# Two key tiles per value product, and expert tiles of 256 entries with streamed up-weights

### What does this kernel compute?

```python
def attention(x):                                   # (16, 512, 256)
    q, k, v = heads(x @ Wq.T + bq), heads(x @ Wk.T + bk), heads(x @ Wv.T + bv)
    scores = q @ k.T * D ** -0.5                    # two corner entries set to -1e9
    return merge(softmax(scores) @ v) @ Wo.T

def experts(x):
    gates = sinkhorn((x @ router_w.T + router_b) / max(temperature, 0.1), iters=3)
    vals, idx = top_k(gates, 2)
    vals = vals / (sum(vals) + 1e-8)
    y = [(relu(x @ wg[e]) * (x @ wp[e])) @ wo[e] for e in range(8)]
    return x + sum over the two chosen e of vals * y[e]

x = x + attention(layernorm(x))
x = x + experts(layernorm(x))
```

### Which lines change?

Attention: the weights of a whole group of four heads are kept (four key tiles rather than a ring of two), and the values of two key tiles are multiplied in one go, in unit 10 of the group and in unit 2 of the next. Expert stage: a tile has 256 entries, there are 71 of them, the hidden values are computed already turned (weights stationary, tokens moving), so their transposes go. Up-weights are streamed for each tile into a ring of two; down-weights are loaded in 16 parts during attention. The table is computed on all partitions as two further routing steps and turned into rows by TensorE. Gathers and adds still take 128 rows each.

```diff
-        prob = sb("prob", [P, 2, GH, N], F32)
+        prob = sb("prob", [P, TT, GH, N], F32)
...
-    RING = 5
+    RING, WEIGHTS, METAS = 4, 2, 8
+    LOOPS = TILES // METAS - 1
...
-            def weigh_values(b, g, t):
-                pe.wait_ge(exp_done, b * UNITS + g * STEP + GH * (t + 1))
-                if t == 0:
+            def weigh_values(b, g, pair):
+                pe.wait_ge(exp_done, b * UNITS + g * STEP + 2 * GH * (pair + 1))
+                if pair == 0:
                     wait(pe, o_read, b * GROUPS + g)
...
+                for t in (2 * pair, 2 * pair + 1):
+                    for j in range(GH):
+                        last = mm(pv[32 * j:32 * j + 32, :], vau[:, t, GH * g + j, :], prob[:, t, j, :],
+                                  t == 0, t == TT - 1)
                 last.then_inc(pv_part, 1)
...
                         if s == 2 and do3:
-                            weigh_values(b3, g3, TT - 1)
-                        if s in (6, 10, 14) and do2:
-                            weigh_values(b2, g2, (s - 6) // 4)
+                            weigh_values(b3, g3, 1)
+                        if s == 10 and do2:
+                            weigh_values(b2, g2, 0)
...
+            def up(i, r, which, o, half, full, read):
+                wait(pe, read, 2 * i + half - 1)
+                for f in range(2 * half, 2 * half + 2):
+                    for k in range(KT):
+                        last = nc.tensor.matmul(o[half][:, f % 2 * TILE:(f % 2 + 1) * TILE],
+                                                wup[:, r % WEIGHTS, which, k, f * P:(f + 1) * P],
+                                                tinT[:, r % 2, k, :], start=k == 0, stop=k == KT - 1)
+                last.then_inc(full, 1)
+
+            def down(i, r, expert):
+                pe.wait_ge(h_set, 2 * i + 2)
+                wait(pe, y_read, i)
+                for h in range(HT):
+                    for f in range(FT):
+                        last = nc.tensor.matmul(psum_y[:, h, :], hid[:, r % 2, f, h * P:(h + 1) * P],
+                                                wos[:, bass.ds(expert * FT + f, 1), :], start=f == 0, stop=f == FT - 1)
+                last.then_inc(y_full, 1)
...
+            def tile(i, r, rounds, first=False, nothing_in=False):
+                if not first:
+                    earlier = expert_of(i - 1)
                 pe.wait_ge(tinT_read, i + 1)
+                pe.wait_ge(up_loaded[r % WEIGHTS], 16 * 2 * (uses(r, rounds, WEIGHTS) + 1))
+                up(i, r, 0, psum_g, 0, g_full, g_read)
+                up(i, r, 1, psum_p, 0, p_full, h_set)
+                if not nothing_in:
+                    turn_in(i + 1, r + 1, rounds)
+                if not first:
+                    down(i - 1, r - 1, earlier)
+                up(i, r, 0, psum_g, 1, g_full, g_read)
+                up(i, r, 1, psum_p, 1, p_full, h_set)
...
             def tile(i, r, rounds, first=False, nothing_in=False):
+                if not first:
+                    add(i - 1, r - 1, 0)
                 if not nothing_in:
-                    gather(i + AHEAD, (r + AHEAD) % RING, rounds + (r + AHEAD) // RING)
+                    gather(i + 1 + AHEAD, r + 1 + AHEAD, rounds)
                 if not first:
-                    add(i - 1, (r - 1) % RING)
+                    add(i - 1, r - 1, 1)
...
+            def load_up(i, r):
+
+                wait_apart(sp, p_full, 2 * (i - (WEIGHTS - 1)))
+                expert = sp.value_load(tabu[0:1, 0, bass.ds(i, 1)], min_val=0, max_val=NE - 1)
+                for which, w in enumerate((wg, wp)):
+                    sp.dma_start(wup[:, r % WEIGHTS, which, :, :],
+                                 w.rearrange("n (k p) f -> p (n k) f", p=P)[:, bass.ds(expert * KT, KT), :])\
+                        .then_inc(up_loaded[r % WEIGHTS], 16)
...
-            for r in range(RING):
+            for r in range(METAS):
                 load_meta(r, r)
-            with sp.Fori(1, NT // RING) as j:
-                for r in range(RING):
-                    load_meta(j * RING + r, r)
+            for r in range(METAS):
+                load_up(r, r)
+            with sp.Fori(1, LOOPS + 1) as j:
+                for r in range(METAS):
+                    load_meta(j * METAS + r, r)
+                    load_up(j * METAS + r, r)
```

More of the change, by code:

```diff
@@ L65 @@
     ("pe", "ranks", 0), ("dve", "positions", 0)]
-ROUTE_EVACS = {"col_turn": "dve", "col_spread": "dve", "col_sums": "act", "ranks": "dve"}
+TABLE_STEPS = [("dve", "table", 0), ("pe", "table_rows", 0)]
+ROUTE_EVACS = {"col_turn": "dve", "col_spread": "dve", "col_sums": "act", "ranks": "dve", "table_rows": "dve"}
+EXPERTS, TOP, TILE = 8, 2, 256
+ENTRIES = TOP * BATCHES * 512
+TILES = (ENTRIES + EXPERTS * (TILE - 1)) // TILE
+LAST_GROUP = len(ROUTE_GROUPS) - 1
 def present(b, who):
@@ L87, in route_places @@
         u = max(UNITS_A_BATCH * (first + count + 1) + 13, free)
-        for eng, name, it in ROUTE_STEPS:
+        for eng, name, it in ROUTE_STEPS + (TABLE_STEPS if n == LAST_GROUP else []):
             while eng == "pe" and not bank_free(u):
@@ L156, in build @@
     J = BATCH_TILES
-    TOP = 2
     GT = 4 * TT
[L159 to L162, removed]
-    RING = 5
+    HT = TILE // P
+    REGION = B * N + TILE
+    BEYOND = TILES - ENTRIES // TILE + 1
+    MOST = B * N // TILE
+    IOTAS = 8
+    RING, WEIGHTS, METAS = 4, 2, 8
+    LOOPS = TILES // METAS - 1
     FT = FF // P
-    assert NT % RING == 0 and B == BATCHES and UNITS == UNITS_A_BATCH
+    assert NE == EXPERTS and ENTRIES == TOP * B * N and TILES <= P
+    assert B == BATCHES and UNITS == UNITS_A_BATCH
     assert out.shape[0] == B * N + P
@@ L256, in build @@
         regoff = sb("regoff", [P, NE], F32)
[L257 to L266, removed]
+        steps_of = sb("steps_of", [P, MOST], F32)
+        tile_no = sb("tile_no", [P, 1], F32)
+        tile_at = sb("tile_at", [P, 1], F32)
+        held = sb("held", [P, NE], F32)
+        reached_tile = sb("reached_tile", [P, NE, MOST], F32)
+        tiles_of = sb("tiles_of", [P, NE], F32)
+        tiles_to = sb("tiles_to", [P, NE], F32)
+        base_of = sb("base_of", [P, NE + 1], F32)
+        base_gap = sb("base_gap", [P, NE], F32)
+        over = sb("over", [P, NE], F32)
+        tile_col = sb("tile_col", [P, 2], F32)
+        tabu = sb("tabu", [1, 2, P], U32)
         padu = sb("padu", [1, NE], U32)
@@ L344, in build @@
         entry_placed = sem("entry_placed")
-        up_loaded = sem("up_loaded")
+        up_loaded = [sem(f"up_loaded{r}") for r in range(WEIGHTS)]
         down_loaded = sem("down_loaded")
-        meta_loaded = [sem(f"meta_loaded{r}") for r in range(RING)]
+        meta_loaded = [sem(f"meta_loaded{r}") for r in range(METAS)]
         tin_loaded = [sem(f"tin_loaded{r}") for r in range(RING)]
@@ L388, in slots_before, with uses @@
             return sum(TOP * group_of(i)[2] for i in range(n))
+        def uses(r, rounds, ring):
+            return rounds * (METAS // ring) + r // ring
         def wait_job(eng, key):
@@ L504, in route @@
                     last = mm(o[:, nt * NE:2 * nt * NE], ones[:, :], chosen[:, 0:nt, :])
+                elif name == "table_rows":
+                    pe.wait_ge(tile_col_set, 1)
+                    for row in range(2):
+                        last = mm(o[0:1, row * P:(row + 1) * P], tile_col[:, row:row + 1], ident[:, :])
                 last.then_inc(job_full[bank], 1)
@@ L528, in score_keys @@
                 mm(s2[:, u % 2, :], kst[0:SROWS, h, t * P:(t + 1) * P], qst[0:SROWS, h, :]).then_inc(s2_full, 1)
-            def weigh_values(b, g, t):
-                pe.wait_ge(exp_done, b * UNITS + g * STEP + GH * (t + 1))
-                if t == 0:
+            def weigh_values(b, g, pair):
+                pe.wait_ge(exp_done, b * UNITS + g * STEP + 2 * GH * (pair + 1))
+                if pair == 0:
                     wait(pe, o_read, b * GROUPS + g)
[L535 to L539, removed]
+                if g == 0:
+                    wait_emptied(pe, ("v_proj", pair, b))
+                for t in (2 * pair, 2 * pair + 1):
+                    for j in range(GH):
+                        last = mm(pv[32 * j:32 * j + 32, :], vau[:, t, GH * g + j, :], prob[:, t, j, :],
+                                  t == 0, t == TT - 1)
                 last.then_inc(pv_part, 1)
@@ L598, in turn_in @@
                 wait(pe, tinT_read, i)
-                for e in range(KT):
-                    last = nc.tensor.transpose(tile_t[:, e * P:(e + 1) * P], tin[:, r, e * P:(e + 1) * P], ident[:, :])
+                for k in range(KT):
+                    for h in range(HT):
+                        last = nc.tensor.transpose(psum_t[:, k, h * P:(h + 1) * P], tin[:, r % RING, h, k * P:(k + 1) * P],
+                                                   ident[:, :])
                 last.then_inc(tinT_full, 1)
-            def up(i, w, o, expert, full, read):
```

(200 more changed lines are left out.)

100 lines of the change are left out of this document (37 added, 63 removed).

### What did one profiled run look like?

How to read it: one execution, slowest core, us unless ns; L and a number is a source line. 1 busy time by engine, 2 the same in 40 slices (tenths; PEclk the granted TensorE clock), 3 DMA queues, 4 the chain that set the end, 5 groups by cost and what they waited for, 6 DMA issues and landing times.

```text
span 2182.6 us, 32972 instructions
## 1 busy us (share of the span) xinstructions
PE 1979.8 (91%) x9452; PEld 1042.9 (48%) x9453; DVE 1138.0 (52%) x2348; ACT 922.9 (42%) x1744; POOL 796.8 (37%) x948
## 2 busy tenths in 40 slices
PE   5999999999999999999999532799999999999997
PEld 3344444444444444444444222466666666666664
DVE  5777777678677678777777224122222222222221
ACT  2666666566666566665656410111111112112111
POOL 2223232222444124542324433344444444444443
PEclk7999999999999999999999865899999999999999
DMA  3222222222222222222212003222222322322222
GB/s 91 72 75 83 91 77 81 70 82 78 63 91 83 68 75 75 93 68 89 71 63 73 30 1 97 35 44 45 47 43 44 48 44 43 46 46 43 45 47 34
DMA packets 160043, 135.93 MB, mean 62 GB/s; under 512 B 45928, under 2 KB 151520, under 8 KB 159936
## 3 DMA queue, kind: packets, MB, share of 16 engines
q1 hardware_dynamic: 129120, 98.66, 14.4%
q0 software_dynamic: 30016, 35.55, 10.3%
q10 hardware_dynamic: 800, 0.39, 0.1%
HBM read 48.39 MB, written 34.88 MB: 38 GB/s over the span
## 4 chain that ended last, share of the span: by engine, by line
PE 81%; ACT 6%; DVE 4%; issue 4%; POOL 3%; DMA 1%; SPq 0%; ACTq 0%; DVEq 0%; POOLq 0%
PE s L607 22%; PE s L400 17%; PE misc L400 14%; PE s L622 11%; PE pv L400 10%; PE s L615 3%; ACT prob L762 2%; POOL slots_scratch L1259 2%; PE s L600 1%; PE misc L452 1%; ACT o L660 1%; DVE mx L1046 1%; PE misc L456 1%; ACT qk L691 1%; PE misc L428 1%
## 5 line engine op out<-in xcount | busy, mean ns | idle before, releaser
L1046 DVE TENSOR_REDUCE mx<-s 128x1 f32<-128x512 f32 x1024 | 680.4, 685 | 292.7 <-PE s L400 280.2
L762 ACT ACTIVATE prob<-s 128x512 f32<-128x512 f32 x1024 | 595.9, 601 | 451.2 <-PE s L400 450.0
L400 PE MATMUL s<-stacks 101*128 101x512 bf16 (+1 forms) x2048 | 602.3, 385 | 42.5 <-ACT prob L762 15.8
L1333 POOL DMA_INDIRECT out<-prob,meta x135 | 213.8, 1584 | 413.3 <-DVE prob L1165 396.5
L826 ACT ACTIVATE xc<-s 128x512 f32<-128x512 f32 x135 | 80.6, 597 | 668.7 <-PE s L607 668.7
L400 PEld LDWEIGHTS s<-stacks 101*128 101x128 bf16 (+1 forms) x2048 | 190.0, 100 | 296.1 <-ACT prob L762 87.6
L1172 DVE TENSOR_TENSOR xc<-xc,s 128x512 f32<-128x512 f32 x135 | 92.8, 687 | 453.2 <-PE s L607 453.2
L400 PE MATMUL pv<-prob,vau 128*32 128x512 f32 x2048 | 274.1, 607 | 0.0
L607 PE MATMUL s<-wgs,attc 128*128 x540 | 258.0, 600 | 1.9 <-DVE attc L1158 1.6
L622 PE MATMUL s<-stacks,attc 128*128 x1080 | 255.6, 379 | 0.8 <-ACT attc L660 0.8
L607 PE MATMUL s<-wps,attc 128*128 x540 | 254.1, 593 | 0.0
(11 more groups left out here) (173 smaller groups left out, 1881.5 us busy)
## 6 DMA issues: line engine op xcount, KB each, us to landing
stacks<-parts SPq DMA_DIRECT2D x762, 64.0 KB, 2.6
xin<-in_L_attn_x SPq DMA_DIRECT2D x16, 512.0 KB, 4.2
xres<-in_L_attn_x SPq DMA_DIRECT2D x16, 512.0 KB, 4.0
xn_scratch<-xn SPq DMA_DIRECT2D x16, 512.0 KB, 3.0
out<-xres SPq DMA_DIRECT2D x16, 512.0 KB, 4.1
wgs<-in_L_ffn_wg SPq DMA_DIRECT2D x16, 256.0 KB, 2.7
wps<-in_L_ffn_wp SPq DMA_DIRECT2D x16, 256.0 KB, 2.9
stacks<-in_L_ffn_wo SPq DMA_DIRECT2D x1, 4096.0 KB, 15.4
```

The lines of the kernel that those rows point to most:

```text
L400: return nc.tensor.matmul(o, l, r, start=start, stop=stop)
L762: nc.scalar.activation(prob[:, t % 2, u % GH, :], s2[:, u % 2, :], ACT.Exp).then_inc(exp_done, 1)
L1046: nc.vector.tensor_reduce(mx[:, g % 2, s % TT, s // TT:s // TT + 1], s1[:, s1_bank(g * STEP + s), :], AX_X, ALU.max)\
L1333: nc.gpsimd.indirect_dma_start(out, bass.IndirectOffsetOnAxis(ap=meta[:, r, 0:1], axis=0), ysb[:, r, :], None, compute_op=ALU.add).then_in ...
```

### How fast was the old version?

| from the profile | us |
|---|---|
| the profiled execution, its span | 2184.31, 2182.6 |
| attention (68 to 1296): span, TensorE busy, VectorE, ScalarE | 1228, 1127, 873, 750 |
| last routing and scatters (1296 to 1370): TensorE busy | 15.5 of 74 |
| expert tiles (1560 to 2183): TensorE busy | 610 of 623 |
| granted clock in attention, in the expert tiles | 0.97, 0.99 |
| index load, gather, add: median from issue to landing (1440 to 2170) | 1.7, 2.8, 3.8 |
| first five index loads, issued one after the other at 1369.40 | 5.18 |
| share of the 16 DMA engines, expert tiles | 0.29 |

### What was expected?

The prediction took TensorE to bound both attention and the expert stage; its terms summed as 13 + 18 - 6 - 5 = 20 us less, 2166 us, range 2135 to 2215.

### Faster or slower?

New time over old: 1.014, so slower.

The changed kernel took 2218.62 us (median of four runs, 2213.28 to 2222.22) against 2188.11 us: 1.014 times as long, 95% interval 1.0111 to 1.017. It is 30 us slower, where 20 us less was forecast.

| stretch | before, us | after, us | difference |
|---|---|---|---|
| start to the store of the last batch's normalized rows | 1319.5 | 1334.4 | +14.9 |
| to the first index load (pads, last scatters) | 49.9 | 53.8 | +3.9 |
| to the first up product | 6.9 | 15.8 | +9.0 |
| to the end of the last product | 794.9 | 788.7 | -6.1 |
| to the end (last adds) | 11.5 | 18.7 | +7.2 |

A forecast was written before the change was run, and what follows sets the result against it.

The forecast's parts named there:

- attention 13 us less: Attention, value products: entries into four column groups halve from 256 to 128, at 0.10 us each, 13 us less.
- expert tiles 18 less: Expert stage on TensorE: 71 tiles of 256 take 768 us against 786 us for 135 of 128, 18 us less.
- first tile 6 more: Expert stage start: first weights issued behind eight index loads of about 1 us each, first product about 6 us later.
- end 5 more: Kernel end: the last tile has two adds, one after the other, about 5 us added.
- the way to the other side: Expert stage: queued index load and two stretched serial adds make TensorE wait, 71 us more, about 2237 us; slower: chance 0.24.
- the step that set the streaming at no cost: Expert stage: 1 MB of weights a tile should land in 4 to 8 us, under the ring's 10.8 us.
- priced at 786 us: Expert stage before the change: 135 tiles of 128 entries at 5.82 us from one start to the next, 786 us.

### Why was the prediction wrong?

The forecast's terms against the same stretches of the two traces: attention 13 us less, measured 14.9 more; expert tiles 18 less, measured 6.1 less; first tile 6 more, measured 9.0; end 5 more, measured 7.2; and 3.9 us before the first index load that the forecast did not have.

**The main cause: the index loads stood behind the streamed weights.** The forecast took 18 us off the expert stage by pricing TensorE alone, 10.8 us for each of 71 tiles, and kept the late index load only as the way to the other side, 1 us in every tile, 71 us in all. The price of a tile was exact: 10.80 us, and 769.4 us for the whole stage once nothing held it up, against 768 us forecast. What failed is the step that set the streaming at no cost because 1 MB lands in less than 10.8 us. It does, as two halves in 3.8 and 5.1 us; but SyncE issues in the order of its program, so the index load of tile 8, the first to reuse one of the eight index buffers, had to wait behind weights that themselves waited for TensorE to free one of their two buffers, and GpSimd stood 8.60 us until it could gather that tile's rows. That wait falls between the two adds of one tile. The adds with their gathers take about as long as TensorE's tile (further adds began 11.3 and 11.7 us apart), so, as I read it, the lead of the gathers, once lost, was not won back: TensorE waited for rows ten times, 14.8 us together, and the kernel ended 18.7 us after the last product. With the index loads issued two tiles earlier, and every weight still streamed, the kernel took 2197.56 us instead of 2218.62, without a wait for rows after the first tile and with 15.5 us behind the last product; with 69 of 71 weight loads left out, it took 2199.45. So about 20 of the 30 us hang on the order of the loads, and the traffic itself costs nothing that these runs can tell apart. An index load landed in a median of 1.8 us without the weights' traffic, 3.9 us behind the weights in the changed kernel and 4.9 us with the loads issued earlier: the later landing did no harm there, the late issue did. The Trainium skill, "DMA: Bandwidth & Descriptors", section "Queues, rings and completion order", says that descriptors are consumed in ring order on each DMA engine. These landings fit that, and no run here separates it from a mere sharing of the DMA engines.

**Attention: the saving was real, and it became waits.** As a miss of the forecast this weighs as much as the index loads: 13 us less were forecast for multiplying the values of two key tiles at once, and it cost about 9. The 13 us, from one switch into the column groups less per pair, were right as a saving of TensorE: a pair takes 1.86 us from start to start, two single steps 0.99 us each, so 0.12 us less for each of 128 pairs, 15 us. The Trainium skill, "TensorEngine Tiling (Array Packing)", section "Key Properties", says that changing the tiling mode drains TensorE. The trace shows that a change costs, those 0.12 us for one way in and out, and not what they consist of. The step that failed is that a saving on the busiest engine shortens the stage. With pairs TensorE waits longer at its scores, for the exponentials (23.8 us instead of 14.7) and for the maxima (11.8 instead of 3.5); that eight value products in one place leave the units between too thin is my reading of it. With the single steps put back and nothing else, the kernel took 2209.23 us: by the medians the pairs cost about 9 us instead of saving 13, and in the two traces the end of attention comes 7.9 us earlier without them. Plain batches took the same, 71.3 and 71.4 us; the loss is in batches with routing steps. In one of them, 3.3 us longer with pairs, TensorE also ran at 1.2 GHz for some 6.7 us instead of 3.5, by my estimate half of that loss.

**The first tile and the last one: mechanism right.** The forecast was 6 us for weights behind eight index loads, and 9.0 us were measured: the index loads were issued over 9 us, and TensorE then stood 7.8 us waiting for the weights. The forecast for two adds in a row at the end was 5 us, and 7.2 us were measured; with the index loads earlier the end was 15.5 us against 11.5 before, so 4.0 us are the two adds and the rest is the late index load again.

**Not seen: what else went through the queue of loads.** The forecast put the moved stores at nothing. The store of 2048 entries of 8 bytes, doubled in size and moved to the end of the first batch, took 7.8 us to land, and the stacks that the second batch starts with came after it. The store among the DMA issues after (KB, median us to landing), then TensorE's timeline after:

```profile
slots_scratch<-padrow SPq DMA_DIRECT2D x1, 16.0 KB, 7.8
```

```profile
91.69 1.04 PE L415 MATMUL s<-stacks 98*128 98x512 bf16 x2 [6.08 <-DMA stacks<-parts]
92.51 1.06 PE L415 MATMUL misc<-xc,wqT 128*128 128x256 f32 x2
93.37 1.06 PE L415 MATMUL s<-stacks 98*128 98x512 bf16 x2
```

From 80 to 95 us the packets of the queue took 91% of the 16 DMA engines' time, against 38% before. TensorE waited 6.08 us and then ran at half its clock for some 6 us (two score products started 0.85 us before the next step instead of 0.44; the granted clock was 0.50 from 92 to 97 us, the level of 1.2 GHz, and 0.93 over the batch instead of 1.00). The batch took 73.7 us instead of 66.65. With this store moved and the first weights loaded early the wait was 2.4 us, the batch took 70.1 us and the kernel 2209.73; with the single value steps as well the batch was back at 66.65 us, the two stores of zeros that had moved with it still in place. So moving the store alone gave back about half of these 7 us in the trace, and the rest went with the pairs. With twice as many pad entries the first index load came 3.9 us later, which was not tried alone.

With the three remedies together, earlier index loads, single value steps and these placements, the kernel took 2175.96 us, 14 us under the kernel before. Its expert stage alone, from the first up product to the end of the last product, was 24.4 us shorter than before (770.5 instead of 794.9): the larger tiles are worth more there than the 18 us forecast, as the stage before was priced at 786 us. The first tile, the end and the stores take part of it back.

### What carries over to other kernels?

Before streaming weights through an in-order queue, list every small load behind them and ask which wait of the large one it inherits; a prefetch is only as early as the instruction in front of it. A saving on the busiest engine is worth what the units around it can use: if it gathers work into lumps, look for what the engine waits for in the units left thin. And a store that nobody waits for can still cost when it shares the queue with a load that somebody does.

### What was not expected of the hardware?

- 16 KB stored as 2048 entries of 8 bytes took 7.8 us to land, longer than the 3.8 to 5.1 us of 512 KB of weights; in the 15 us around it the packets of that queue took 91% of the 16 DMA engines' time, at a mean of 122 GB/s.
- The adds into DRAM landed in a median of 3.8 us without the streamed weights and 4.1 us beside them, so 1 MB per 10.8 us disturbed them little at the median; single ones took up to 7.0 us.
